# One exponential moved across a temperature step, scores issued two heads at a time, one context product issued later

**Trace summary.** The page is one execution under the profiler, slowest core; times in us unless marked ns, Lnnn a source line. Parts: engine busy times, 40 slices in busy tenths (PEclk is TensorE's granted clock), DMA queues, the critical chain, the costliest instruction groups (busy, mean ns, idle before and its releaser), DMA issues.

```text
span 182.1 us, 3176 instructions; the slowest of 8 cores (180.9 to 182.1 us)
## 1 busy us (share of the span) xinstructions
PE 173.4 (95%) x1159; PEld 116.1 (64%) x1159; DVE 110.5 (61%) x287; ACT 116.3 (64%) x219; POOL 51.4 (28%) x70
## 2 busy tenths in 40 slices
PE   7799999999999999999999999998999999899892
PEld 2244453354445555769999986787767776647892
DVE  2299999899951301572314143898668475384884
ACT  3639898889979798484463656567856664515530
POOL 4039995899960000005844120000000000000000
PEclk9999999999999999999999999999999999999999
DMA  4889930000004200658400000244000000000000
GB/s 134 231 189 251 380 138 4 4 2 0 0 5 152 107 0 4 210 211 168 91 4 0 0 0 4 59 103 87 14 4 0 0 4 0 0 0 4 2 0 29
DMA packets 4119, 11.80 MB, mean 65 GB/s; under 512 B 488, under 2 KB 1800, under 8 KB 3464
## 3 DMA queue, kind: packets, MB, share of 16 engines
q1 hardware_dynamic: 4104, 11.60, 22.3%
HBM read 9.09 MB, written 0.13 MB: 51 GB/s over the span
## 4 chain that ended last, share of the span: by engine, by line
PE 81%; DVE 7%; ACT 5%; DMA 3%; issue 2%; SPq 0%; DVEq 0%
PE ps L117 18%; PE ps L106 15%; PE ps L1194 8%; PE ps L1458 7%; PE ps L624 5%; PE ps L1435 5%; PE ps L723 4%; PE ps L679 4%; DMA keys<-in_keys 3%; PE ps L588 2%; PE ps L1422 2%; PE ps L1423 2%; PE ps L598 1%; ACT L883 1%; PE ps L1739 1%
## 5 line engine op out<-in xcount | busy, mean ns | idle before, releaser
L117 PE MATMUL ps<-zeros 128*128 128x512 bf16 x169 | 44.0, 392 | 1.2 <-DVE zeros L1051 1.2
L117 PEld LDWEIGHTS ps<-zeros 128*128 128x128 bf16 x169 | 15.3, 100 | 20.7 <-issue 6.6
L951 ACT ACTIVATE e1all<-ps,minv 128x512 f32<-128x512 f32 x32 | 20.3, 693 | 4.0 <-DVE minv L1069 3.9
L1524 ACT ACTIVATE e1all<-e1all,mn 128x768 f32<-128x768 f32 x16 | 15.0, 938 | 11.0 <-DVE mn L1615 10.8
L106 PE MATMUL ps<-XnTp,W1p 128*128 128x256 f32 x150 | 21.7, 290 | 0.1
L1121 DVE BATCH_NORM_STATS2 bst<-e1all 128x6 f32<-128x512 f32 x32 | 20.4, 680 | 0.7 <-ACT e1all L951 0.5
L1069 DVE TENSOR_REDUCE minv<-ps 128x2 f32<-128x1024 f32 x16 | 19.3, 1211 | 0.7 <-PE ps L624 0.7
L106 PEld LDWEIGHTS ps<-XnTp,W1p 128*128 128x128 f32 x150 | 18.8, 189 | 1.1 <-ACT XnTp L1223 0.5
L1231 ACT ACTIVATE e1all<-ps,late 128x256 f32<-128x256 f32 x32 | 12.5, 472 | 9.4 <-PE ps L106 9.4
L444 POOL TENSOR_TENSOR W1p<-W1raw,W1p 128x512 fp32r<-128x512 f32 (+1 forms) x10 | 15.5, 1548 | 0.8
L1194 PE MATMUL ps<-W,e1all 128*128 128x128 f32 x128 | 15.5, 276 | 0.0
(11 more groups left out here) (232 smaller groups left out, 306.4 us busy)
## 6 DMA issues: line engine op xcount, KB each, us to landing
W1raw<-in_eW SPq DMA_DIRECT2D x2, 1024.0 KB, 16.3
W<-in_eW SPq DMA_DIRECT2D x2, 1024.0 KB, 12.9
W1raw<-in_up SPq DMA_DIRECT2D x1, 1152.0 KB, 6.1
e1all<-in_wod SPq DMA_DIRECT2D x1, 832.0 KB, 8.1
e2all<-in_wqkv SPq DMA_DIRECT2D x1, 768.0 KB, 9.7
Kc<-e2all SPq DMA_DIRECT2D x2, 384.0 KB, 4.5
keys<-in_keys SPq DMA_DIRECT2D x1, 516.5 KB, 6.0
Kc<-Kc SPq DMA_DIRECT2D x1, 384.0 KB, 4.1
```

The costliest lines, as they stand in the source:

```text
L117: nc.tensor.matmul(t["ps"][:, bank, :], t["zeros"][:, 0:P], t["zeros"][:, :], start=True, stop=True)
L951: a = nc.scalar.activation(t["e1"][h % NE1ST][:, q, :], ps[:, 2 * (h % 2) + q, :], ACT.Exp, scale=-1.0, bias=t["minv"][h // GH][:, h % SID ...
L1524: nc.scalar.activation(e, e, ACT.Exp, scale=-1.0, bias=t["mn"][:, u % 2:u % 2 + 1], accum_out=t["den1"][:, u:u + 1]).then_inc(s["e_ready"], 1)
```

**Old kernel.**

| what | value |
| --- | --- |
| time, median of 3 runs | 183.87 us (183.82 to 183.91) |
| profiled execution: its own time | 183.84 us |
| profiled execution: span of the slowest core (core 5) | 182.1 us |
| spans of the 8 cores | 180.9 to 182.1 us |
| granted TensorE clock, mean of each core | 0.997 to 1.000 |
| busy share: TensorE, ScalarE, VectorE, GpSimd | 95%, 64%, 61%, 28% |
| share of the chain that ended last: TensorE, VectorE, ScalarE | 81%, 7%, 5% |
| ScalarE ends the row maxima of the second group (L984) | 51.63 us |
| ScalarE ends the last exponential of the second pass (L974) | 70.64 us |
| TensorE begins the products behind the first experts (L106) | 107.64 us |

**Computes.**

```python
# layer 1: 16 heads of 8, 256 queries, 512 keys; done twice over the same scores
scores = qk / sqrt(dk)
feats  = stack([scores.mean, scores.max(-1).mean, var(softmax(scores)).mean])   # per head
hidden = gelu(feats @ w1.T + b1); hidden = gelu(hidden @ w2.T + b2)
t      = exp(clip(hidden @ w3.T + b3, LOG_T_MIN, LOG_T_MAX))                    # per head
x      = x + softmax(qk / (2 * t)) @ V @ Wo.T
# layer 2: x = x + top-1 of 8 experts (silu)
# layer 3: the context and the latents x give keys and values
xn = layernorm(context); ln = layernorm(x)
k, v = split(concat([xn, ln]) @ Wkv)          # v of the four context tiles: "values' products" V1
x = x + layernorm(softmax(mask(ln @ Wq @ k.T)) @ v @ Wo)
# layer 4: x = x + top-2 of 8 experts + a shared one
```

**Modification.** Six edits. (1) ScalarE takes the exponential of head 4 ahead of the Gelu table load, and TensorE forms its scores in place of three matmuls on zeros. (2) The scores of heads 5 to 14 are formed in pairs, head 15 alone; before, heads 6 and 7 were formed alone and the others in pairs. (3) Eleven matmuls on zeros fewer stand in this stage. (4) The values' product of context tile 1 (three matmuls of 512 columns) moves from the second pass behind the first experts, and its copy from VectorE to ScalarE. (5) VectorE copies the first output before it scales the temperatures. (6) Behind the first experts six matmuls on zeros fewer are issued, and ScalarE copies the context values of tiles 2 and 3 behind the Exp table load and the latents' copy, not ahead of them.

```diff
@@ attention0_tensor, temperature1
-            keep_busy(nc, t, 3, s2_banks(ALONE)[0])
+            keep_busy(nc, t, 3, s2_banks(ALONE + 1)[0])
@@ attention0_tensor
     g = ALONE
     maxima_transpose(1)
-    keep_busy(nc, t, 3, 6)
+    score2(g)
+    keep_busy(nc, t, 1, 6)
     values(0, range(1))
     temperature1(1)
     values(0, range(1, 2))
     temperature2(1)
-    score2_pair(g)
+    score2_pair(g + 1)
     values(0, range(2, KT))
     temperature3(1)
-    score2_free(g + 2)
-    keep_busy(nc, t, 3, s2_banks(g + 2)[0])
-    score2(g + 2)
+    score2_pair(g + 3)
     values1(0)
-    score2_free(g + 3)
-    keep_busy(nc, t, 4, s2_banks(g + 3)[0])
-    score2(g + 3)
+    score2_pair(g + 5)
     pe.wait_ge(s["ot0_out"], 1)
-    keep_busy(nc, t, 3, 6)
-    for k in range(1, QUADS - 1):
-        score2_pair(g + 4 * k)
-        if k == 1:
-            values1(1)
-        else:
-            pe.wait_ge(s["ot0_out"], k)
-            keep_busy(nc, t, 3, 6)
-        values(k, range(1))
-        score2_pair(g + 4 * k + 2)
-        values(k, range(1, KT))
+    keep_busy(nc, t, 2, 6)
+    values(1, range(1))
+    score2_pair(g + 7)
+    values(1, range(1, KT))
+    score2_pair(g + 9)
+    pe.wait_ge(s["ot0_out"], 2)
+    keep_busy(nc, t, 2, 6)
+    values(2, range(1))
+    score2(g + 11)
+    values(2, range(1, KT))
     output_transposes(0)
     values(QUADS - 1)
-NV1 = 2
+NV1 = 1
@@ attention0_scalar
+    exps2(ALONE)
     load_table(nc, t, ACT.Gelu, 2)
     temperature(1)
     load_table(nc, t, ACT.Exp, 3)
-    for g in range(H0 - LAG - 1, H0):
+    for g in range(ALONE + 1, H0):
         exps2(g)
-        if g == H0 - LAG:
+        if g == ALONE + 2:
             inverse(1)
@@ attention0_vector
     temperature_log(1)
+    output_copy(0)
     temperature_scale(1)
     values1_out(0)
-    output_copy(0)
-    values1_out(1)
@@ attention1_tensor
-    keep_busy(nc, t, 8, 0)
+    keep_busy(nc, t, 2, 0)
@@ attention1_scalar
     load_table(nc, t, ACT.Sqrt, 6)
-    for j in range(NV1, KT):
+    def context_values(j):
         act.wait_ge(s["v1_mm"], j + 1)
         nc.scalar.copy(t["V1"][:, j, :, :], ...).then_inc(s["v1_out"], 1)
-        if j == KT - 2:
-            root(act, nc, t, t["r1"], t["mv"][:, :, 1], s["x2_stats"], s["x2_root"])
+    context_values(1)
+    root(act, nc, t, t["r1"], t["mv"][:, :, 1], s["x2_stats"], s["x2_root"])
     load_table(nc, t, ACT.Exp, 7)
     act.wait_ge(s["lat_mm"], 1)
     nc.scalar.copy(t["LTp"][0][:, SK:NK1], ps[:, 7, 0:SQ]).then_inc(s["lat_high"], 1)
+    for j in range(2, KT):
+        context_values(j)
```

**Forecast.** From 51 to 72 us it took ScalarE's exponentials and TensorE's gapless chain to bind each other. It summed 183.87 - 1.2 (this stage) - 0.1 (behind the first experts) = 182.6 us, range 181.8 to 183.7.

**After the run.** New time over old: 1.0283, so slower.

| | before | after |
| --- | --- | --- |
| time, median | 183.89 us (183.82 to 183.99, 4 runs) | 189.14 us (188.94 to 189.47, 4 runs) |
| ratio to before, 95% interval | | 1.0283 (1.027 to 1.0297) |
| profiled execution: time, span of the slowest core | 183.84 us, 182.1 us | 189.23 us, 187.4 us |
| spans of the 8 cores in it | 180.9 to 182.1 us | 180.6 to 187.4 us |

The kernel became 2.8% slower, 5.25 us. The page of the kernel after shows where the time went: its row PEclk, the clock that TensorE was granted in 40 slices of the span in tenths of full speed, was 9 (90% or more) everywhere before.

The account below looks back on a forecast made before the run.

Parts of the forecast that it names:

- the schedule: Stage from 51 to 72 us: head 15 ends near 69.0 us, not 70.64; TensorE's chain near 70.9, not 72.10; gain 1.2 us.
- 0.1 forecast: Behind the first experts: Exp table 0.5 us earlier, but the latents' copy waits for transposes; some 0.1 us gained.
- The scores of heads 13 and 14: End of TensorE's chain: they wait for head 11, about 64.6 us; the work behind them ends near 70.9 us.
- the three zeros (0.75 us): Ahead of head 7's scores: with these matmuls gone and pairs a head earlier, ScalarE's 0.85 us wait goes away.
- the step that counted the zeros as pure gain: TensorE's chain, 51 to 72 us: loses 0.89 us of moved product and some 2.7 us of zeros; the last stretch shrinks less.
- counter-case: Same stage: without zeros TensorE idles, its clock falls, scores and values take twice as long; about 185 us; slower 0.13.
- about 2 us in several pieces: TensorE's idle time in this stage without the zeros, named in the forecast as what could lower its clock.

**Why the prediction was wrong.**

**The outcome's main cause.** The change took matmuls on zeros out of TensorE's waits, the granted clock then fell from 2.4 to 1.2 GHz on nearly every core (30 of 32 core runs; in the profiled execution between 57.4 and 60.4 us), and its slowest core stayed there for some 17 us. With four zeros put back ahead of the scores of heads 7 and 8 and two ahead of those of heads 9 and 10, all else as changed, the kernel took 182.30 us in place of 189.14, and no core lost its clock. With the seven zeros ahead of the scores of heads 6 and 7 taken out of the kernel before, and nothing else, that kernel took 189.88 us.

**Right: the schedule.** I forecast that head 4's exponential fits ahead of the gelu pair, that head 5 begins near 57.0 us, that the last exponential ends near 69.0 us and the last values' product near 70.9 us. On the core that kept its clock they stand at 56.88, 68.48 and 70.60 us. On cores whose stage began within 0.1 us of each other, the stage's output reached ScalarE at 73.04 us after and at 74.52 us before: about 1.4 us gained, 1.2 forecast. Behind the first experts it was 0.18 us (2.74 to 2.56 us between two copies), 0.1 forecast. The predicted 182.6 us is about what the change gives once the clock is held: 182.30 us, 1.77 less than the kernel before on the same chip, where 1.3 was forecast.

Two readings in it were off and cost little. The scores of heads 13 and 14 were to wait for head 11; on that core TensorE came to them from its values' product without a wait, and its last wait was 0.17 us ahead of heads 11 and 12. And the three zeros (0.75 us) named as the cause of ScalarE's wait for head 7 are a row that stands behind that head's scores; ahead of them stood four (0.88 us). The wait went all the same.

**Wrong: the step that counted the zeros as pure gain.** The sum took "some 2.7 us of zeros" off TensorE's chain and put no price on their absence; the fall of the clock stood beside it as a counter-case, with 0.13 on slower. It took the clock of 1.00 before as given, when zeros held it: without them it fell, and with them put back it did not. The profile before had the warning: TensorE counted 4.00 us busy in the four from 56 us on with seven zeros among them, and the useful work around them is, but for the context products, scores on 25 rows and values of 32 columns. The idle was even in the forecast, as about 2 us in several pieces. It was 0.98, 0.56 and 0.17 us on the core that kept its clock, and the first piece was enough on the six cores that fell before the second could come.

**Wrong: the size of the strongest counter-case.** It said that scores and values take twice as long "for a few microseconds", about 185 us. On the cores that fell the clock stayed low for about 7 to 17 us (a mean of 0.981 and of 0.954 over spans of 183.1 and 187.4 us), 24 values' matmuls took 2.72 us instead of 1.43, and the slowest core came out 6.8 us behind the one that kept its clock. Nor did it reckon with the slowest of eight: in the four runs a core at a mean clock of 0.954 had a span near 187 us, one at 0.972 near 184, one at 0.98 near 183. Only 9 of 32 core runs were at 0.954 to 0.955, but each run had at least one, so the time hardly scatters (188.94 to 189.47 us).

**What idle time alone does not explain.** With both waits filled by narrow matmuls (scores on 25 of the array's 128 rows, formed once more) TensorE was busy 2.92 of 3.00 us on the slowest core before its clock fell to 0.50, and the kernel took 188.31 us; with zeros over the whole array in the same places it took 182.30. The Trainium skill, "TensorE: Matmul & The Clock Gate", Part 1, says that a monitor sets the clock by how busy TensorE has lately been, and that this monitor's ratio takes two values only, half and full. The trace agrees on the two levels (0.50 and 1.00 in whole stretches). On the first point the measurement decides: by the profile's busy share that core lacked only 0.08 us, so the busy time that the profile counts is not all that the clock goes by. Why narrow matmuls do less stays open: the zeros differ from the scores in rows (128 and 25), in length (512 and 256 columns) and in type (bf16 and f32), and these were not tried apart. Nor was what ends the low stretch, which lasted about 7 us on one core and 17 us on another with the same program.

**What to carry to other kernels.**

A matmul whose result nobody reads may carry the clock of the next 7 to 17 us, as it did here: before taking one out, see what work over the whole array is left around it, and try one over the whole array in each wait that a better schedule opens (six of them, which moved the scores behind them by no more than 0.1 us, turned 189.1 us into 182.3 here). TensorE's busy share does not tell whether a stage is safe: narrow matmuls filled it here, and 13 of 32 core runs lost the clock. When a program runs on eight cores, look at the clock and span of each: the core that kept its clock shows what the schedule is worth, and the slowest one what the loss costs.

**What the runs showed of the hardware.**

- In a stage of mostly narrow matmuls, one wait of 0.97 to 0.98 us was enough to lose the clock on six of eight cores in the profiled execution; a seventh lost it behind a second wait of 0.56 us. With the first wait filled and the second left, no mean clock in 80 core runs was under 0.991.
- The same program with the same idle loses the clock on one core and not on another: 2.02 us busy of the three from 56 to 59 us on both, then 0.50 on core 0 and 1.00 on core 3. In the kernel before without seven of its zeros, two cores waited 1.22 us and kept the clock, and one that waited 0.99 us lost it.
- With both waits filled by matmuls on 25 of 128 rows, 13 of 32 core runs lost the clock, one of them after 2.92 us busy of 3.00; with matmuls on zeros over the whole array in the same places all 32 held it.
